# New instruction orders for a four-layer graph kernel, the row of inverse root degrees expected later, and small filler products in two pairs

## The chip, the cores and the metric

The program runs on all 8 cores of one Trainium2 chip, in one launch. Every core works on two of the 16 batch entries and the cores exchange nothing. The metric is the device time of the slowest core in microseconds (us). TensorE is called PE (its weight loads PEld), VectorE DVE, ScalarE ACT, GpSimd POOL, SyncE SP.

## What is computed

The input x is 16 x 512 x 128 and adj is a 512 x 512 matrix. Four layers follow each other, each of them `x = layernorm(x + layer(x))`:

```python
# L0, five times: gated update, m = adj @ h
z = sigmoid(av @ w3.T + u3);  r = sigmoid(av @ w4.T + u3)      # av = [m, m], u3 = h @ u3_w.T + b
h = (1 - z) * h + z * tanh(av @ w5.T + (r * h) @ u5.T)
# L1: relu of x and two hops over adj, times Theta
# L2: attention masked by adj: exp(8*tanh(q k / 8 sqrt(d))) * adj, normalised, times x, times v
# L3: out = x Ws0 + (L x) Ws1 + (2 L L x - x) Ws2 + bias
deg = A.sum(axis=1);  dinv = where(deg > 0, 1 / sqrt(safe), 0)   # A is adj without its diagonal
L = -(dinv[:, None] * A * dinv[None, :])
```

The matrix L depends on adj alone. It is prepared while layer L0 runs and is first used in layer L3.

## The kernel before

**Tiling.** A core holds 2 lanes (batch entries) of 2 halves (256 of the 512 nodes): 4 units, numbered 0 to 3. Units 0 and 1 are lane 0, units 2 and 3 are lane 1. Every large product is made in split precision: an operand becomes a high and a low part, and three products are added. One such product takes a 128 x 128 weight and a 128 x 256 moving operand; it is called a pass here.

**Stages.** X0 loads and transposes x. Then come five times A (m = adj @ h), R (gate r), U (gate z and the new h) and T (transpose back), which are stages 1 to 20; then XA, Y, Z, ZT for layer L1, G, S, SL, VT for L2, and XA, Y, Z, ZT3 for L3, stages 21 to 32. In the first A the matrix adjT arrives in four chunks from HBM: "A in c" needs the high part of chunk c, "A rest c" and "A last" its low part.

**Order.** The four engines run one instruction list each, in order. The lists come from a planner that runs ahead of the launch. `OPS` and `SHARED` hold each operation with an engine, a cost in ns, the signals it waits for, and for what comes from HBM an expected arrival. `PLAN` (by stage, one number for each unit) and `SHARED_PLAN` (one number for each chunk) hold a due time in ns for every operation. `play` simulates the engines: each takes, of the operations that are ready, the one that can start first, and of equals the one due first. `timetable` sorts the starts into the four lists. The planned numbers are never seen by the chip, which waits on semaphores alone, but they decide who stands behind whom. An operation that stands at the head of a list and is not ready holds up everything behind it on that engine.

**Shared operations.** They belong to no unit:

- "adj hi", "adj lo", "diagonal", "degree": adj is split, its diagonal cleared and its rows summed (ACT L842, POOL L1135 and L1153, DVE L983).
- "positive", "safe a", "safe b", "pow", "dinv", "negative": the small steps to dinv (DVE L986 to L1004, POOL L1157).
- "dinv row": SP stores dinv to HBM (L599), waits until it has landed, and loads it back as a row repeated on all 128 partitions (L601). In the plan it is one operation of the engine "dma".
- "lap rows", "lap diagonal", "lap scaled", "lap hi", "lap lo", for four chunks: the matrix L and its split (POOL L1164, POOL L1169, ACT L846, ACT L850, POOL L1160).
- "keep warm": PE multiplies a tile of ones by itself; nothing reads the result. Six products, recorded as 12 PE instructions because 32-bit operands take two. At the very start PE does 7 more of them (L616).

The lists meet the memory system in SP's queue, which issues x of lane 0, the four chunks of adjT, the u weights, x of lane 1, the w weights, biases, qk weights, adj and the late weights, in this order.

Lines of PE that the prediction names: L637 a transpose, L656 and L657 "A in", L653 "A rest", L621 "keep warm", L642 and L643 products with a weight's high and low part. Of ACT: L866 n_hi of X0, L870 and L873 its t_hi and hT, L881 the tanh of R, L862 every plain copy.

Of the kernel before, what the change touches and what calls it, by code (L numbers as in the profile page):

```python
# [22 lines left out]
HALVES = 2  # L23
# [6 lines left out]
for step in range(STEPS):  # L30
# [9 lines left out]
W = 3 * PASS  # L40
# [94 lines left out]
    "G": [("G xv", "pe", 2 * W // 2 + 36, "bank0", "t_lo"),  # L135
# [13 lines left out]
ADJT_AT, U_AT, W_AT, BIASES_AT, QK_AT, LATE_AT = (4600, 7200, 8000, 8900), 9400, 11600, 11800, 12200, 19500  # L149
ARRIVES = {"X0 n_hi": (3900, 10200), "X0 turn": (3900, 10200)}  # L150
SHARED = {}
# [3 lines left out]
SHARED["keep warm", 0] = ("pe", 1340, [], 0)  # L155
# [23 lines left out]
SHARED["dinv row", 0] = ("dma", 5500, [("dinv", 0)], 0)  # L179
# [17 lines left out]
for layer, lo in [(1, "adj lo"), (3, "lap lo")]:  # L197
# [192 lines left out]
def graph():  # L390

    nodes, start = {}, {}
# [841 lines left out]
```

## Time and profile before

| | us |
|---|---|
| time, median of 3 runs | 145.35 (145.06 to 145.45) |
| the profiled execution | 146.78 |
| its span, slowest core (6) | 145.1 |
| spans of the 8 cores | 141.5 to 145.1 |
| PE busy on core 6 | 135.5 (93%) |
| DVE, ACT, POOL busy | 102.4 (71%), 90.1 (62%), 53.8 (37%) |

The span runs from a core's first to its last instruction; the profiled execution's own time is 1.7 us more. All rows are of core 6 where no other core is named. PE is busy nearly everywhere, so that time in which it idles, or runs slowly, is what can be got back.

### The profile page before, as it was taken

How to read it: one execution, taken by the hardware profiler on the slowest of the kernel's cores; microseconds unless marked ns; L12 is line 12 of the kernel's file. 1: busy time of each engine (PE TensorE's matmuls, PEld its weight loads, DVE VectorE, ACT ScalarE, POOL GpSimd, SP SyncE). 2: the span in 40 equal slices, each digit the busy share in tenths (PEclk: the TensorE clock that was granted, in tenths of full speed). 3: DMA queues.
4: the chain of work that ended last, by engine and by line, in shares of the span. 5: the costliest groups of instructions: out<-in, count | busy, mean ns of one | idle time of the engine just before them, and what ended most of it. 6: DMA issues, size and time to landing. Idle time of an engine off the chain costs nothing.

```text
span 145.1 us, 3026 instructions; the slowest of 8 cores (141.5 to 145.1 us)
## 1 busy us (share of the span) xinstructions
PE 135.5 (93%) x1076; PEld 132.7 (91%) x1076; DVE 102.4 (71%) x332; ACT 90.1 (62%) x234; POOL 53.8 (37%) x73
## 2 busy tenths in 40 slices
PE   6899999899999949999999999999989999999950
PEld 6699999899999949999999899999989999999940
DVE  0574799789986915778699988376399677720773
ACT  3765598978687856998684763435775664434220
POOL 1000037977542199979023322411021232330131
PEclk9999999999999995999999999999999999999998
DMA  3999300000000500000000000000000000000022
GB/s 106 257 250 316 143 0 5 0 5 0 0 1 5 72 0 0 2 5 0 0 2 5 2 0 0 5 0 0 0 0 7 0 0 5 0 0 0 5 72 72
DMA packets 2991, 4.86 MB, mean 33 GB/s; under 512 B 544, under 2 KB 1312, under 8 KB 2976
## 3 DMA queue, kind: packets, MB, share of 16 engines
q1 hardware_dynamic: 2976, 4.66, 11.6%
q8 instruction: 9, 0.15, 0.5%
q14 instruction: 6, 0.05, 0.1%
HBM read 4.13 MB, written 0.53 MB: 32 GB/s over the span
## 4 chain that ended last, share of the span: by engine, by line
PE 66%; DVE 14%; ACT 7%; DMA 6%; POOL 2%; issue 2%; POOLq 1%; DVEq 0%; ACTq 0%
PE bank L670 7%; PE bank L664 7%; PE bank L663 7%; PE bank L637 5%; PE bank L812 5%; PE bank L642 4%; PE bank L647 4%; PE bank L643 4%; DMA dinv_scratch<-deg 3%; DMA dinv_row<-dinv_scratch 3%; PE bank L724 3%; PE bank L759 2%; PE bank L758 2%; PE bank L616 2%; PE bank L764 2%; DVE stats L1080 2%
## 5 line engine op out<-in xcount | busy, mean ns | idle before, releaser
L1184 POOL TENSOR_TENSOR rstd<-rstd,neg_half 128x2 f32<-128x2 f32 x16 | 11.2, 702 | 38.8 <-DVE rstd L1089 38.7
L1180 POOL TENSOR_TENSOR t_lo<-hT,t_hi 128x256 fp32r<-128x256 f32 x16 | 11.8, 738 | 15.9 <-ACT t_hi L862 15.9
L663 PE MATMUL bank<-adjT_hi,n_hi 128*128 128x256 f32 x64 | 17.0, 290 | 0.0
L664 PE MATMUL bank<-adjT_lo,n_hi 128*128 128x256 f32 x64 | 17.0, 289 | 0.0
L1018 DVE TENSOR_TENSOR n_lo<-bank,n_hi 128x256 fp32r<-128x256 f32 x24 | 10.0, 420 | 9.4 <-ACT n_hi L862 9.2
L862 ACT ACTIVATE n_hi<-bank 128x256 fp32r<-128x256 f32 x24 | 9.2, 389 | 7.1 <-PE bank L759 5.4
L1018 DVE TENSOR_TENSOR q_lo<-bank,q_hi 128x256 fp32r<-128x256 f32 x24 | 10.1, 419 | 4.0 <-ACT q_hi L862 3.6
L670 PE MATMUL bank<-adjT_hi,n_lo 128*128 128x256 f32 x64 | 12.7, 291 | 0.0
L664 PEld LDWEIGHTS bank<-adjT_lo,n_hi 128*128 128x128 f32 x64 | 12.5, 196 | 0.0
L663 PEld LDWEIGHTS bank<-adjT_hi,n_hi 128*128 128x128 f32 x64 | 12.4, 194 | 0.0
L642 PE MATMUL bank<-m_hi,w_hi 128*128 128x256 f32 x40 | 11.7, 297 | 0.0
L637 PE MATMUL bank<-ident,hT 128*128 128x128 f32 x56 | 10.7, 276 | 0.8 <-DVE hT L1055 0.4
L643 PE MATMUL bank<-m_hi,w_lo 128*128 128x256 f32 x40 | 11.1, 284 | 0.0
L647 PE MATMUL bank<-m_lo,w_hi 128*128 128x256 f32 x40 | 10.8, 287 | 0.0
L862 ACT ACTIVATE q_hi<-bank 128x256 fp32r<-128x256 f32 x24 | 9.2, 385 | 2.5 <-DVE bank L1038 1.3
L1018 DVE TENSOR_TENSOR m_lo<-bank,m_hi 128x256 fp32r<-128x256 f32 x20 | 8.3, 420 | 3.3 <-ACT m_hi L862 3.2
L888 ACT ACTIVATE bank<-bank,bias 128x256 f32<-128x256 f32 x20 | 8.8, 447 | 2.9 <-PE bank L724 2.8
L881 ACT ACTIVATE bank<-bank,bias 128x256 f32<-128x256 f32 x20 | 9.0, 450 | 2.4 <-PE bank L647 2.0
L862 ACT ACTIVATE m_hi<-bank 128x256 fp32r<-128x256 f32 x20 | 7.6, 386 | 4.0 <-PE bank L670 2.8
L670 PEld LDWEIGHTS bank<-adjT_hi,n_lo 128*128 128x128 f32 x64 | 10.0, 198 | 0.0
L892 ACT ACTIVATE v_buf<-bank,bias 128x256 f32<-128x256 f32 x20 | 9.4, 477 | 0.6 <-PE bank L647 0.5
L1038 DVE SCALAR_TENSOR_TENSOR bank<-bank,hT 128x256 f32<-128x256 f32 x20 | 8.6, 429 | 1.6 <-ACT bank L881 1.4
(155 smaller groups left out, 486.8 us busy)
## 6 DMA issues: line engine op xcount, KB each, us to landing
At_f<-adjT SPq DMA_DIRECT2D x4, 256.0 KB, 5.1
A_f<-adj SPq DMA_DIRECT2D x1, 1024.0 KB, 10.5
late_raw<-late_w SPq DMA_DIRECT2D x1, 576.0 KB, 11.4
x_in<-x SPq DMA_DIRECT2D x2, 256.0 KB, 5.1
out<-x_nat SPq DMA_DIRECT2D x4, 128.0 KB, 1.7
w_raw<-w_w SPq DMA_DIRECT2D x1, 384.0 KB, 7.4
dinv_row<-dinv_scratch SPq DMA_DIRECT2D x1, 256.0 KB, 4.3
u_raw<-u_w SPq DMA_DIRECT2D x1, 128.0 KB, 6.5
```

The costliest lines, as they stand in the source:

```text
L637: mm = pe.transpose(bank0[u][:, c * P:(c + 1) * P], src(c), ident[:])
L642: pe.matmul(dst, w_hi[:, w, :], mv_hi, start=start, stop=False)
L643: pe.matmul(dst, w_lo[:, w, :], mv_hi, start=False, stop=False)
L647: return pe.matmul(dst, w_hi[:, w, :], mv_lo, start=False, stop=stop)
L663: pe.matmul(b1, n_hi[k][:, c, :], mat_hi[:, c, own], start=start and c == 0, stop=False)
L664: pe.matmul(b1, n_hi[k][:, c, :], mat_lo[:, c, own], start=False, stop=False)
L670: mm = pe.matmul(b1, n_lo[k][:, c, :], mat_hi[:, c, own], start=False, stop=c == C - 1)
L862: act.activation(dst, src, ACT.Copy).then_inc(sig[signal][u], 1)
L892: act.activation(v_buf[u][:], b1, ACT.Tanh, bias=bias[:, BV:BV + 1]).then_inc(sig["v_tanh"][u], 1)
L1018: dve.tensor_tensor(dst, src, hi.bitcast(F32), ALU.subtract).then_inc(sig[signal][u], 1)
L1180: pool.tensor_tensor(t_lo[k][:, own], hT[u][:], t_hi[k][:, own].bitcast(F32), ALU.subtract)\
L1184: pool.tensor_tensor(rstd[u][:, 1, :], rstd[u][:, 0, :], neg_half[:, 0:HC], ALU.pow)\
```

## The change

- Expected arrivals in the plan are new: chunks of adjT, u, w, biases, qk, the late group, and x of both lanes.
- The planned cost of "dinv row" goes from 5500 to 9100 ns, that of "G xv" from 396 to 620 ns. The operations themselves are the same.
- "keep warm" was one operation of six products between "A rest0" of lane 0 and "X0 turn" of lane 1. Now it is two operations of two products each: one between "X0 turn" and "A in0" of lane 0, the other where the old one was.
- All due times in `PLAN` and `SHARED_PLAN` are new, and with them the order on each engine.

```diff
-    "G": [("G xv", "pe", 2 * W // 2 + 36, "bank0", "t_lo"),
+    "G": [("G xv", "pe", 620, "bank0", "t_lo"),
...
-ADJT_AT, U_AT, W_AT, BIASES_AT, QK_AT, LATE_AT = (4600, 7200, 8000, 8900), 9400, 11600, 11800, 12200, 19500
-ARRIVES = {"X0 n_hi": (3900, 10200), "X0 turn": (3900, 10200)}
+ADJT_AT, U_AT, W_AT, BIASES_AT, QK_AT, LATE_AT = (5200, 6900, 7700, 8900), 9500, 12300, 12700, 13300, 21800
+ARRIVES = {"X0 n_hi": (4300, 10400), "X0 turn": (4300, 10400)}
...
-SHARED["keep warm", 0] = ("pe", 1340, [], 0)
+SHARED["keep warm", 0] = ("pe", 640, [], 0)
+SHARED["keep warm", 1] = ("pe", 640, [], 0)
...
-SHARED["dinv row", 0] = ("dma", 5500, [("dinv", 0)], 0)
+SHARED["dinv row", 0] = ("dma", 9100, [("dinv", 0)], 0)
...
 PLAN = {
...
-    18: (66895, 69829, 75771, 76245), }, "R r_tanh": { 2: (14859, 15459, 16299, 21128),
-    6: (26342, 28813, 32914, 33514), 10: (40324, 39844, 46935, 48740), 14: (53236, 53952, 60410, 62119),
+    18: (67232, 70145, 76407, 75933), }, "R r_tanh": { 2: (15077, 15557, 16517, 21000),
+    6: (26372, 26852, 33182, 34982), 10: (40136, 42032, 46802, 48417), 14: (54050, 55499, 61176, 62105),
...
-    8: (32147, 35239, 39484, 42409), 12: (46407, 46671, 52972, 56275), 16: (59839, 61075, 67030, 69769), },
+    8: (32055, 35627, 39872, 42677), 12: (46150, 48775, 53176, 54928), 16: (60392, 61841, 67592, 69721), },
...
-    0: (6050, 6385, 11494, 14119), }, "X0 turn": { 0: (3900, 4065, 10242, 10407), }, "XA hi0": {
+    0: (6714, 7049, 11958, 13050), }, "X0 turn": { 0: (4300, 4465, 10400, 10685), }, "XA hi0": {
...
 SHARED_PLAN = {
...
-    "degree": (25935, 28220, 31379, 34764,), "diagonal": (24720, 27500, 30280, 33060,), "dinv": (37984,),
-    "dinv row": (38084,), "keep warm": (6540,), "lap diagonal": (46094, 48984, 51874, 56094,),
-    "lap hi": (48220, 51523, 55448, 59055,), "lap lo": (54064, 57434, 58824, 60214,),
-    "lap rows": (44484, 46734, 49624, 52514,), "lap scaled": (47293, 50559, 54574, 57823,), "negative": (38419,),
...
+    "degree": (28275, 31940, 34215, 35380,), "diagonal": (27020, 31220, 33300, 34660,), "dinv": (40072,),
+    "dinv row": (40172,), "keep warm": (4630, 7204,), "lap diagonal": (51782, 54672, 57562, 61082,),
+    "lap hi": (54408, 56995, 60656, 63601,), "lap lo": (59752, 61722, 64452, 65842,),
+    "lap rows": (50172, 52422, 55312, 58202,), "lap scaled": (53440, 56121, 59475, 62727,), "negative": (42083,),
...
-        nodes["keep warm", 0][2].append((u, at["A rest0", 1]))
-        nodes[HALVES + u, at["X0 turn", 0]][2].append(("keep warm", 0))
+        nodes["keep warm", 0][2].append((u, at["X0 turn", 0]))
+        nodes[u, at["A in0", 1]][2].append(("keep warm", 0))
+        nodes["keep warm", 1][2].append((u, at["A rest0", 1]))
+        nodes[HALVES + u, at["X0 turn", 0]][2].append(("keep warm", 1))
...
-FILLS = 6
+FILLS = 2, 2
...
-                    for n in range(FILLS):
+                    for n in range(FILLS[c]):
                         pe.matmul(bank0[HALVES + n % HALVES][:, 0:P], ones[:], ones[:], start=True, stop=True)
```

Some places in the new order, read from all the new due times. "A last", the last operation of the first A, of unit 0 is due at 10565 and its copy "A m_hi" at 11014, ahead of t_hi and hT of lane 1 on ACT. On ACT "lap scaled" of chunk 0 stood right behind "R r_tanh" of stage 10, unit 2 (46935 before). Between these two there are now 13 operations of the units: q_hi and r_tanh of R, z_tanh and v_tanh of U, m_hi of the next A, t_hi and n_hi of T. On POOL "lap rows" of chunk 0 now stands behind "T t_lo" of stage 12, units 0 and 1 (45962 and 48587), where it stood ahead of both. "T t_lo" of stage 16, unit 0, is due at 63052, its t_hi at 60085, and the "R u3 lo" on PE that reads it at 65310. "w sums" is due at 12300 and "qk" on PE at 13730 (16342 before). "v lo" moves from 21336 to 26725, "XA hi0" of layer 3 is due at 110225 at the earliest.

## Rows read from the trace of the kernel before

**Rows 1.** Spans of two of the eight cores, with mean granted TensorE clock.
```profile
core 0: 141.5 us, clock 0.989
core 6: 145.1 us, clock 0.984
```

**Rows 2.** The page's 40 slices of 3.6 us: PE busy and PE's granted clock.
```profile
PE   6899999899999949999999999999989999999950
...
PEclk9999999999999995999999999999999999999998
```

**Rows 3.** Timeline of ACT on core 6, 49.9 to 53.3 us: start, duration, operation, idle before.
```profile
49.93 0.46 ACT L881 ACTIVATE bank<-bank,bias 128x256 f32<-128x256 f32 x1
52.55 0.72 ACT L846 ACTIVATE A_f<-A_f,deg 128x512 f32<-128x512 f32 x1 [2.17 <-POOL A_f L1169]
```

**Rows 4.** Timeline of PE on core 6, 51.3 to 54.0 us.
```profile
51.34 0.40 PE L670 MATMUL bank<-adjT_hi,n_lo 128*128 128x256 f32 x2
53.60 0.39 PE L642 MATMUL bank<-q_hi,w_hi 128*128 128x256 f32 x1 [1.86 <-ACT q_hi L862]
```

**Rows 5.** Timelines of DVE, SP and POOL on core 6: from dinv to the first chunk.
```profile
41.08 0.16 DVE L1000 TENSOR_TENSOR deg<-deg 128x4 f32<-128x4 f32 x1
...
41.27 0.33 SPq L599 DMA_DIRECT2D dinv_scratch<-deg  x1
45.92 0.33 SPq L601 DMA_DIRECT2D dinv_row<-dinv_scratch  x1
...
50.29 1.55 POOL L1164 TENSOR_TENSOR A_f<-At_f,dinv_row 128x512 f32<-128x512 f32 x1 [4.93 <-DMA dinv_row<-dinv_scratch]
```

**Rows 6.** Core 6 by windows: length; PE, PEld, DVE, ACT, POOL busy; clock; DMA.
```profile
54.90:58.35 3.45, 3.45 (x19) 3.45 (x18) 1.94 (x5) 2.50 (x7) 3.45 (x5) 0.51 0.00 0
```

**Rows 7.** Core 0, PE alone, by windows: length, PE busy, clock, DMA.
```profile
50.00:53.00 3.00, 1.73 (x14) 1.00 0.00 0
53.00:56.00 3.00, 3.00 (x28) 1.00 0.00 0
```

**Rows 8.** Core 5's timelines of SP, POOL and ACT: the same steps.
```profile
39.33 0.33 SPq L599 DMA_DIRECT2D dinv_scratch<-deg  x1
...
49.15 1.51 POOL L1164 TENSOR_TENSOR A_f<-At_f,dinv_row 128x512 f32<-128x512 f32 x1 [5.72 <-DMA dinv_row<-dinv_scratch]
...
51.38 0.72 ACT L846 ACTIVATE A_f<-A_f,deg 128x512 f32<-128x512 f32 x1 [2.93 <-POOL A_f L1169]
```

**Rows 9.** Timeline of PE on core 6, 4.4 to 12.9 us.
```profile
4.47 1.11 PE L637 MATMUL bank<-ident,x_in 128*128 128x128 f32 x4
6.15 0.58 PE L656 MATMUL bank<-adjT_hi,n_hi 128*128 128x256 f32 x1 [0.56 <-ACT adjT_hi L824]
...
7.60 2.76 PE L621 MATMUL bank<-ones 128*128 128x128 f32 x12
10.01 0.56 PE L656 MATMUL bank<-adjT_hi,n_hi 128*128 128x256 f32 x1
10.37 0.38 PE L657 MATMUL bank<-adjT_hi,n_lo 128*128 128x256 f32 x1
10.59 0.29 PE L656 MATMUL bank<-adjT_hi,n_hi 128*128 128x256 f32 x1
10.71 0.28 PE L657 MATMUL bank<-adjT_hi,n_lo 128*128 128x256 f32 x1
...
12.26 0.60 PE L637 MATMUL bank<-ident,x_in 128*128 128x128 f32 x4
```

**Rows 10.** Timeline of ACT on core 6: x of lane 1, and what follows.
```profile
10.27 0.72 ACT L866 ACTIVATE n_hi<-x_in 128x256 fp32r<-128x256 f32 x2
12.68 0.38 ACT L873 ACTIVATE hT<-bank 128x256 f32<-128x256 f32 x1 [1.69 <-PE bank L637]
```

**Rows 11.** Core 0, timeline of PE: transposes of lane 1.
```profile
10.81 0.66 PE L637 MATMUL bank<-ident,x_in 128*128 128x128 f32 x4
```

**Rows 12.** A DMA issue: size, median us from issue to landing.
```profile
w_raw<-w_w SPq DMA_DIRECT2D x1, 384.0 KB, 7.4
```

More of the change, by code:

```diff
@@ L221 @@
 PLAN = {
[82 rows of a table removed]
-    23: (80211, 81507, 89223, 90519), 31: (115649, 118006, 127333, 125227), }, "norm moments": {
-    20: (71627, 75216, 80944, 81606), 24: (88548, 90538, 98838, 99500), 28: (104347, 108806, 114759, 117496),
-    32: (128533, 126687, 131865, 131006), }, "norm n_hi": { 20: (74012, 77391, 83264, 85112),
-    28: (106740, 111412, 117112, 119794), }, "norm n_lo": { 20: (74489, 77868, 83862, 85589),
-    28: (107217, 111889, 117589, 120271), }, "norm normed": { 20: (73187, 76656, 82455, 84472),
@@ L309 @@
-    24: (90026, 92032, 100328, 101520), 28: (106062, 110511, 116472, 119154), 32: (129765, 128021, 133430, 132238),
-    }, "norm rstd": { 20: (72337, 75926, 81704, 83192), 24: (89050, 91040, 99598, 100790),
-    28: (105332, 109781, 115261, 118424), 32: (129035, 127189, 132700, 131508), }, "norm stats": {
-    20: (71115, 74704, 80224, 81094), 24: (88036, 89641, 98080, 98988), 28: (103292, 108294, 114247, 116984),
-    32: (127636, 126175, 131353, 130494), }, "norm summed": { 20: (70653, 74034, 79762, 80609),
@@ L314 @@
-    24: (87574, 89179, 97618, 98503), 28: (102525, 107527, 113480, 115832), }, "norm var_eps": {
-    20: (72112, 75701, 81479, 82967), 24: (88825, 90815, 99373, 100250), 28: (105107, 109556, 115036, 118199),
-    32: (128810, 126964, 132142, 131283), },
[82 rows of a table added]
+    23: (80373, 81669, 89385, 90681), 31: (116891, 117291, 125573, 126869), }, "norm moments": {
+    20: (71789, 75378, 81824, 81674), 24: (90708, 87990, 96522, 99113), 28: (107169, 108806, 113649, 118428),
+    32: (129625, 126281, 132942, 132083), }, "norm n_hi": { 20: (74160, 77553, 84936, 84089),
@@ new lines @@
+    28: (109648, 111613, 116035, 120300), }, "norm n_lo": { 20: (74637, 78030, 85458, 84758),
+    28: (110363, 112090, 116512, 120777), }, "norm normed": { 20: (73349, 76818, 84296, 83449),
+    24: (91940, 89222, 97754, 100631), 28: (108956, 110973, 115280, 119660), 32: (130857, 127817, 134507, 133315), },
+    "norm rstd": { 20: (72499, 76088, 82869, 82199), 24: (91210, 88492, 97024, 99901),
+    28: (108184, 109693, 114151, 118930), 32: (130127, 126783, 133777, 132585), }, "norm stats": {
+    20: (71277, 74866, 81289, 80904), 24: (90196, 87478, 96010, 98601), 28: (106657, 108086, 113137, 117916),
@@ L317 @@
+    32: (129113, 125769, 132430, 131571), }, "norm summed": { 20: (70815, 74196, 80569, 80164),
+    24: (89734, 87016, 95548, 97313), 28: (105417, 107319, 112370, 117149), }, "norm var_eps": {
+    20: (72274, 75863, 82101, 81974), 24: (90985, 88267, 96799, 99676), 28: (107959, 109468, 113926, 118705),
+    32: (129902, 126558, 133219, 132360), },
 }
 SHARED_PLAN = {
-    "adj hi": (20608, 22679, 23352, 25329,), "adj lo": (22600, 25380, 28160, 30940,),
-    "adjT hi": (4778, 7200, 8000, 8900,), "adjT lo": (5450, 7872, 8672, 9572,), "biases": (12579,),
@@ L321 @@
-    "degree": (25935, 28220, 31379, 34764,), "diagonal": (24720, 27500, 30280, 33060,), "dinv": (37984,),
-    "dinv row": (38084,), "keep warm": (6540,), "lap diagonal": (46094, 48984, 51874, 56094,),
-    "lap hi": (48220, 51523, 55448, 59055,), "lap lo": (54064, 57434, 58824, 60214,),
-    "lap rows": (44484, 46734, 49624, 52514,), "lap scaled": (47293, 50559, 54574, 57823,), "negative": (38419,),
[3 rows of a table removed]
+    "adj hi": (22031, 22815, 23642, 24426,), "adj lo": (24900, 27680, 29800, 31880,),
+    "adjT hi": (5442, 6900, 7700, 8900,), "adjT lo": (6114, 7572, 8372, 9572,), "biases": (13385,),
```

162 rows, old and new, of tables (PLAN, SHARED_PLAN) are left out of this document.

## The prediction

> **What bounds the kernel now.** I read the table of busy times first: PE is busy for 135.5 of 145.1 us on the slowest core, more than 30 us ahead of DVE. Then the 40 slices [rows 2]: PE stands at nine tenths almost everywhere, except at the start, at the end and in the fifteenth slice (50.8 to 54.4 us), where it shows 4. One slice later the granted clock shows 5. So PE is the bound, and there is one hole, with slow work behind it. The third view is the list of all cores: the spans differ by 3.6 us although every core does the same work [rows 1].
>
> The timelines around the hole say what it is. ACT finishes a tanh that began at 49.93 and is next to run "lap scaled" of chunk 0 (L846). That operation begins at 52.55, after 2.17 us of idling for POOL [rows 3]. Behind it in ACT's list stands a q_hi, and PE waits 1.86 us for just that q_hi [rows 4]. POOL had its own wait: "lap rows" begins at 50.29, 4.93 us after POOL ran out of other work, when the row of dinv lands [rows 5]. So the chain is dinv, store, load, rows, diagonal, ACT, and only then the work of the units. Nothing of layer L3 is needed at that time; PE starves because of the order of the list alone.
>
> The planner explains the size. It had dinv at 37.984 and "lap scaled" at 47.293, 9.31 us apart. On the chip dinv began at 41.08 and the chain to "lap scaled" took 52.55 - 41.08 = 11.47 us [rows 3, 5]. The rest of the plan was late by a constant amount: dinv by 3.10, the tanh of stage 10 unit 2 (planned at 46.935) by 2.99. 11.47 - 9.31 = 2.16, the wait of ACT to the hundredth. Core 5 tests this: its chain from the store to "lap rows" took 9.82 us where core 6 took 9.02 [rows 5, 8], 0.80 more, and its ACT waited 2.93 where 2.16 + 0.80 = 2.96 is expected [rows 8].
>
> Behind the hole, between 54.90 and 58.35, the granted clock is 0.51, the lower level (1.2 GHz) of the two [rows 6]. At the start of the kernel two successive passes begin 0.22 us apart at 10.37 and 0.12 us apart at 10.59 [rows 9], which is the same step, there upward. Core 0 idles 1.27 us at the same place and keeps clock 1.00 [rows 7]. It has the shortest span.
>
> **The change part by part: the row.** The new plan has dinv at 40.072 and "lap scaled" at 53.440, 13.37 us apart, with 13 operations of the units moved ahead of it on ACT. The chip's chain is unchanged at 11.47 us, so that "lap scaled" should be ready 13.37 - 11.47 = 1.90 us before ACT comes to it (1.10 on core 5). No wait is left if the lateness of the plan is again constant between the two. What the hole gives back on core 6 is PE's idle time, 1.86 us [rows 4], and the slow stretch: 3.45 us at clock 0.51 [rows 6], of which 3.45 x 0.49 = 1.69 is the most it can give. Its 19 recorded passes at 0.12 would need 2.28, and 3.45 - 2.28 = 1.17 is the least, since passes cut by its edges are counted whole. I take 1.5, nearer to the clock's figure. Gain: 3.4 us on core 6 and only 1.27 us on core 0 [rows 7].
>
> What is late next: the four chunks on ACT and POOL move 5 to 6 us back in the plan. Their last step is due at 65.8 and its first reader, "XA hi0" of layer 3, at 110.2. That cover of more than 40 us makes the delay free. On POOL the row's wait now has "T t_lo" of stage 12, units 0 and 1, ahead of it instead of behind. SP issues the same two transfers in the same order; its next work is the output at the end. The tightest place behind the chunks is "T t_lo" of stage 16 unit 0: due at 63.05, with 0.7 us of work and 0.3 us to the reader it is ready at 64.1 for a product due at 65.3. I cost it at nothing; without that 1.2 us of slack PE would lose microsecond for microsecond.
>
> **The fillers.** The old six products occupy PE from 7.60 to 10.01, 2.41 us for 12 recorded instructions, 0.20 each [rows 9]. Two products are four instructions, 0.80 us. The first pair falls between the transposes, whose successor could start at about 5.2, and "A in0", which starts at 6.15 after 0.56 us of idling for adjT [rows 9]. 5.2 + 0.8 = 6.0, so it is hidden; without that gap it would cost 0.8. The second pair ends at 7.60 + 0.80 = 8.40, where the old fillers ended at 10.01. "A in1" can follow, for it waits for nothing there. 16 passes stand before the transposes of lane 1. At the slow pace of 0.22 nine of them fit between 8.40 and 10.37, where core 6 went over to the fast pace [rows 9]; seven more at 0.12 end at 11.2. The transposes began at 12.26 [rows 9]. Gain 1.06 us. x of lane 1 is there at 10.27 [rows 10], so the most it can be is 12.26 - 10.4 = 1.86, if the clock rises earlier. On core 0, where x came late, transposes began at 10.81 already [rows 11]: gain 0. Below, bound of a loss: if the clock rises only when the 16 passes are over, they end at 8.40 + 16 x 0.22 = 11.92, still 0.3 early, and each further slow microsecond costs 0.45. I take 1.0, between 0 and 1.9.
>
> Here a rule of the chip bears on it. What the rows show: PE was at work from 1.1 us on with one gap of 0.56 us, and the spacing of the passes halves at 10.6 [rows 9]. The Trainium skill, "TensorE: Matmul & The Clock Gate", part 1 on the HAM clock gate, holds that the default state is throttled and sustained activity releases it; by that rule closing the 0.56 us gap favours an early rise, while fewer fillers and waits for adjT chunks speak against it. By the first the sum would be 0.8 us lower, by the second up to 1.5 us higher.
>
> **Everything else that is ordered anew.** ACT now stands in front of "A m_hi" of unit 0 before t_hi and hT of lane 1. It needs "A last" of unit 0, one pass behind the first transposes. Before, ACT idled 1.69 us at this place anyway [rows 10]. "w sums" and "qk" wait for weights; w lands 7.4 us after its issue [rows 12], which SP makes at 4.1 us, so at 11.5, and the new plan expects it at 12.3; qk is the second issue behind it and is expected at 13.3. DVE's "v lo" leaves the place beside POOL's "adj lo"; I take nothing for it. "G xv" costs what it cost: 620 is a number of the planner. All other orders are permutations of the same work on an engine with nine tenths of load. The new plan is neither better nor worse in what it can show me, so 0, with 0.6 us either way.
>
> **Sum.** Core 6: 145.1 - 1.86 - 1.5 - 1.0 = 140.7. Core 0: 141.5 - 1.27 - 0 = 140.2. So the cores come together and the slowest is at about 140.7. With the 1.7 us around the span the profiled execution would take 142.4, against 146.78, 4.4 less. The median before is 145.35, 1.4 under the profiled execution. If that is an offset of profiling the median falls by all of 4.4, to 140.9. If it is instead that the slowest core usually loses less in the hole (core 0 shows how little it can be), only 3.0 to 3.2 remain: 142.3. I lean to the second and say 142.0.
>
> **Rivals.** First, the clock at the start: with fewer fillers PE idles for chunks 2 and 3 and stays at the lower level for some 3.4 us longer, as behind the old hole [rows 6]. Against it: 16 passes fill the time until x comes. Price 1.5 and the 1.0 not gained: 142.0 + 2.5 = 144.5; half of it, the gain alone lost, 143.0.
>
> Second, the new order has a hole of its own, at a place where the planner's costs are wrong as they were for the row. One such hole with slow work behind it costs what the old one did, 3.4 us at most, mostly less: 144.0 to 145.4. For it: the old plan had one such hole in 140 us. Against it: the plan's lateness stayed within 0.1 us from dinv to the tanh before the hole [rows 3, 5].
>
> Third, the change doesn't do what it says: ACT still waits at L846, because the plan's lateness shrinks between 40 and 53 us or DVE brings dinv late. It needs 1.9 us of that; each further microsecond gives one back. Time 143.5 to 145.
>
> Fourth, slower: the row lands later than on any core seen, because the store and the load lengthen once the cores, now in step, issue them together. The two legs took 4.6 and 4.4 us on core 6 [rows 5]. A loss begins when the sum grows by more than the 1.9 of slack and the 3.4 + 1.0 gained elsewhere are spent, thus at about 15 us where 9.0 was seen; then ACT, POOL's t_lo and PE stall in turn: 147.
>
> **How the numbers follow.** Forecast 142.0 with 0.68, its own range 140.5 to 143.3. Clock at the start 0.10 (143.0 to 144.5). A new hole 0.12 (144.0 to 145.4, a third of it within the bound). Still waiting 0.05. Slower 0.05. A difference below 0.3%, 0.44 us, is about what a measurement of this kernel can't tell from none. Faster takes 0.68 + 0.10 + 0.07 + 0.03 = 0.88, the same 0.06, slower 0.06. The range of 8 in 10 reaches down to 140.4, the full difference and the early clock in part, and up to 144.6.
>
> **What would show it.** Right: PE's slice 15 at 9 and no clock below 9 behind it; L846 without an idle time before it; "lap rows" still waiting for the row, about 9 us after the store; L621 in two groups of four instructions near 5.2 and 7.6; transposes of lane 1 near 11.2 on core 6; cores within 1 us of each other. Wrong: ACT idle before L846, a clock dip in any other slice, passes 0.22 us apart beyond 10.4 us, or PE idle for a named release that it did not have.

## The result and the profile after

The changed kernel takes 141.22 us (median of 4, 141.12 to 141.89) against 145.2 us, ratio 0.9735, 95% interval 0.970 to 0.977: 4.0 us less. The forecast was 142.0. In some of the runs below an execution fell in a slower state of the chip (one execution of 157 to 159 us in three of the kernels, two of 146.5 to 147.0 in each 13 of the kernel before), which the ratios leave out and the medians don't.

All cores, with the mean granted clock, in the profiled execution of 141.21 us; [rows 1] answers to it.

```profile
core 0: 138.9 us, clock 0.991
core 1: 139.1 us, clock 0.999
core 2: 138.5 us, clock 0.995
core 3: 139.3 us, clock 1.000
core 4: 139.5 us, clock 0.990
core 5: 138.9 us, clock 0.996
core 6: 139.2 us, clock 0.996
core 7: 138.7 us, clock 0.990
```

The spans lie within 1.0 us, where they lay 3.6 us apart. The 40 slices of the slowest core, number 4, answer to [rows 2]:

```profile
PE   6989999999999999999999999999999999999950
...
PEclk9999999999999999999999999999999999999995
```

The hole in the fifteenth slice is gone and no clock digit falls before the end. The 8 of slice 8 (25 to 29 us) is gone as well, and the 8 near 107 us; a new 8 stands in slice 3. The place of the old hole, first ACT, then POOL, then SP of core 4. They answer to [rows 3, 5]; the program's lines have moved by 3, so that L846 is L849 and L1164 is L1167.

```profile
54.06 0.39 ACT L865 ACTIVATE n_hi<-bank 128x256 fp32r<-128x256 f32 x1
54.32 0.73 ACT L849 ACTIVATE A_f<-A_f,deg 128x512 f32<-128x512 f32 x1
54.94 0.45 ACT L884 ACTIVATE bank<-bank,bias 128x256 f32<-128x256 f32 x1
```

```profile
49.51 0.74 POOL L1183 TENSOR_TENSOR t_lo<-hT,t_hi 128x256 fp32r<-128x256 f32 x1 [1.94 <-ACT t_hi L865]
50.21 1.56 POOL L1167 TENSOR_TENSOR A_f<-At_f,dinv_row 128x512 f32<-128x512 f32 x1
51.84 0.61 POOL L1172 TENSOR_SCALAR_AFFINE_SELECT A_f<-A_f 128x512 f32<-128x512 f32 x1
```

```profile
41.10 0.33 SPq L602 DMA_DIRECT2D dinv_scratch<-deg  x1
44.90 0.33 SPq L604 DMA_DIRECT2D dinv_row<-dinv_scratch  x1
```

ACT runs "lap scaled" between two operations of the units, without idling. The first chunk was ready on POOL at 52.45, 1.9 us earlier: the slack of 1.90 that the prediction read from the two plans. From the store to "lap rows" it is 9.11 us; POOL did not wait for the row here, but came to "lap rows" straight from t_lo.

The start, PE on core 4, answers to [rows 9]:

```profile
4.25 1.06 PE L640 MATMUL bank<-ident,x_in 128*128 128x128 f32 x4
5.11 1.06 PE L624 MATMUL bank<-ones 128*128 128x128 f32 x4
6.30 0.58 PE L659 MATMUL bank<-adjT_hi,n_hi 128*128 128x256 f32 x1
6.68 0.38 PE L660 MATMUL bank<-adjT_hi,n_lo 128*128 128x256 f32 x1
6.90 0.28 PE L659 MATMUL bank<-adjT_hi,n_hi 128*128 128x256 f32 x1
7.02 0.28 PE L660 MATMUL bank<-adjT_hi,n_lo 128*128 128x256 f32 x1
7.13 0.40 PE L656 MATMUL bank<-adjT_lo,n_hi 128*128 128x256 f32 x2
7.37 0.60 PE L624 MATMUL bank<-ones 128*128 128x128 f32 x4
8.57 0.38 PE L659 MATMUL bank<-adjT_hi,n_hi 128*128 128x256 f32 x1 [0.59 <-ACT adjT_hi L827]
...
10.88 0.38 PE L640 MATMUL bank<-ident,x_in 128*128 128x128 f32 x2
```

Spacings go from 0.22 us (6.68 to 6.90) to 0.12 us (6.90 to 7.02): the fast pace is there 3.7 us earlier than on core 6 before (core 6 itself has it at 6.37 now). PE now idles 0.59 us for a chunk instead, and the transposes of lane 1 begin at 10.88, the latest of the eight cores; the earliest are at 9.95.

### The profile page after: what moved, and what is told of

The parts are those of the page before. It is cut to its first block, busy times and chain, and to the rows that moved or that the text cites. A ratio compares the mean times of both kernels' runs of the same rounds, so it can differ in the third digit from the quotient of the medians.

```text
span 139.5 us, 3018 instructions; the slowest of 8 cores (138.5 to 139.5 us)
## 1 busy us (share of the span) xinstructions
PE 132.5 (95%) x1072; PEld 129.8 (93%) x1072; DVE 102.5 (73%) x332; ACT 90.8 (65%) x234; POOL 53.7 (38%) x73
## 4 chain that ended last, share of the span: by engine, by line
PE 82%; DVE 7%; DMA 4%; ACT 2%; issue 1%; SPq 1%; POOLq 1%; POOL 0%; DVEq 0%
PE bank L666 10%; PE bank L667 10%; PE bank L673 10%; PE bank L650 6%; PE bank L645 6%; PE bank L646 6%; PE bank L640 6%; PE bank L815 5%; DMA At_f<-adjT 4%; PE bank L727 4%; PE bank L762 3%; PE bank L761 3%; PE bank L767 2%; PE bank L803 1%; PE bank L656 1%; PE bank L659 1%
## 5 line engine op out<-in xcount | busy, mean ns | idle before, releaser
L1187 POOL TENSOR_TENSOR rstd<-rstd,neg_half 128x2 f32<-128x2 f32 x16 | 11.2, 699 | 40.0 <-DVE rstd L1092 40.0
L1183 POOL TENSOR_TENSOR t_lo<-hT,t_hi 128x256 fp32r<-128x256 f32 x16 | 11.8, 738 | 31.3 <-ACT t_hi L865 31.3
L667 PE MATMUL bank<-adjT_lo,n_hi 128*128 128x256 f32 x64 | 16.5, 282 | 0.0
L673 PE MATMUL bank<-adjT_hi,n_lo 128*128 128x256 f32 x64 | 12.2, 287 | 0.0
L667 PEld LDWEIGHTS bank<-adjT_lo,n_hi 128*128 128x128 f32 x64 | 12.2, 190 | 0.0
L673 PEld LDWEIGHTS bank<-adjT_hi,n_lo 128*128 128x128 f32 x64 | 9.5, 189 | 0.0
L1053 DVE SCALAR_TENSOR_TENSOR bank<-bank,v_buf 128x256 f32<-128x256 f32 x20 | 8.6, 431 | 1.0 <-ACT v_buf L895 0.5
```

The source lines that it names most:

```text
L667: pe.matmul(b1, n_hi[k][:, c, :], mat_lo[:, c, own], start=False, stop=False)
L673: mm = pe.matmul(b1, n_lo[k][:, c, :], mat_hi[:, c, own], start=False, stop=c == C - 1)
L1183: pool.tensor_tensor(t_lo[k][:, own], hT[u][:], t_hi[k][:, own].bitcast(F32), ALU.subtract)\
L1187: pool.tensor_tensor(rstd[u][:, 1, :], rstd[u][:, 0, :], neg_half[:, 0:HC], ALU.pow)\
```

## The experiments

Each kernel was timed beside the kernel before. Two readings of each core serve below: the start of the lane 1 transposes (its *turn*), and the span less that start, which is what everything behind the first load takes. For the kernel before the latter is 130.1 to 130.7 us on cores 0, 1 and 7 and 132.8 to 133.5 on the five cores with a slow stretch.

**The row alone.**

```diff
 (kernel before)
-SHARED["dinv row", 0] = ("dma", 5500, [("dinv", 0)], 0)
+SHARED["dinv row", 0] = ("dma", 9100, [("dinv", 0)], 0)
```

> The kernel before with the planned cost of the row of dinv at 9100 ns and nothing else; all lists stay as they were up to the lap chunks. If the hole behind L846 is the main cause: no wait of ACT at L846, no slow stretch of PE, 2.2 to 3.4 us less, 141.9 to 143.1. If it is the new due times everywhere that matter (rival), this alone gives under 1 us, above 144.3.

Measured: 143.74 against 145.3 us, ratio 0.989 (0.982 to 0.996). No core waits at L846 and none has a slow stretch. The span less the turn is 129.9 to 130.0 us on every core; spans are 140.2 to 142.1. The time gained 1.6 us, less than the 2.2 expected at least, for two reasons. The slowest core is now one whose start was late, core 7, with its turn at 12.16 us and a span of 142.1. And the new planned cost sorts the lists of all four engines anew behind the first lap chunk, which costs every core 0.7 us between 74 and 97 us (the table further down). Core 7's PE at the start:

```profile
6.64 0.58 PE L656 MATMUL bank<-adjT_hi,n_hi 128*128 128x256 f32 x1 [1.33 <-ACT adjT_hi L824]
...
8.09 2.33 PE L621 MATMUL bank<-ones 128*128 128x128 f32 x12
10.17 0.36 PE L656 MATMUL bank<-adjT_hi,n_hi 128*128 128x256 f32 x1
...
12.16 0.60 PE L637 MATMUL bank<-ident,x_in 128*128 128x128 f32 x4
```

**The fillers alone.**

```diff
 (kernel before)
-FILLS = 6
+FILLS = 2, 2
-    "dinv row": (38084,), "keep warm": (6540,), "lap diagonal": (46094, 48984, 51874, 56094,),
+    "dinv row": (38084,), "keep warm": (4230, 6540,), "lap diagonal": (46094, 48984, 51874, 56094,),
```

The lines on "keep warm" in `SHARED`, `graph` and `shared` are changed as in the change.

> The kernel before with the fillers in two pairs and nothing else; no other entry of any list moves. My step of 1.0 us: 144.3, with PE's transposes of lane 1 near 11.2 us instead of 12.3 where the clock rose late, and the wait at L846 unchanged at about 2.2 us, because the chain of dinv moves forward with the rest. Rival: fewer fillers leave the clock at its lower level longer, transposes no earlier than 12 us and a time of 145.3 or more.

Measured: 145.0 against 145.3 us, ratio 0.9968 (0.9928 to 1.0007): nothing that can be told from zero, where I expected 1.0. The turns are earlier, 10.21 to 11.13 us (10.30 to 12.26 before). The wait at L849 (L846 by the lines of the kernel before) is still there on all cores, 0.98 to 2.16 us. Two cores decide. Core 0 and core 1, the windows behind the hole (length, PE busy and instructions, granted clock):

```profile
core 0 of [0, 1, 2, 3, 4, 5, 6, 7], span 143.4 us
...
54.00:57.00 3.00, 3.00 (x18) 0.57 0.00 0
```

```profile
core 1 of [0, 1, 2, 3, 4, 5, 6, 7], span 141.8 us
...
54.00:57.00 3.00, 3.00 (x28) 1.00 0.00 0
```

Their turns are 10.57 and 10.60 and PE idled 1.84 and 1.78 us in the hole, yet one has 18 instructions in a window where the other has 28, and a span longer by 1.6 us. Core 4 idled 1.78 us like core 1 and has the slow stretch like core 0. These cores came to the hole alike; the slow stretch is a second price, and it makes the slowest of eight cores slow even when most go free of it. In the two fastest of the ten executions, 143.23 and 143.68 us, no core has a mean clock under 0.988. (The Trainium skill, "TensorE: Matmul & The Clock Gate", part 1, calls the number of slow matmuls at a start run-variable, since the monitor runs freely. At the start of the kernel before the fast pace begins at 6.1 to 6.2 us on three cores and at 9.9 to 10.6 us on five, which agrees; that two like cores part behind a hole is of the same kind.)

**Both.** The two edits together, on the kernel before with its arrivals and due times.

> The kernel before with both edits, old arrivals and old due times. If the two steps add up and the new due times are worth nothing: within 0.4 us of the changed kernel, 141.0 to 141.7. If the new due times have a part of their own: 142 or more.

Measured: 142.82 against 145.3 us, ratio 0.984 (0.979 to 0.988). Together they bring 2.5 us, more than 1.6 + 0.3, since each alone leaves some core with the other's loss. The span less the turn is 129.9 to 130.0 us on all cores; for the changed kernel it is 128.5 to 128.8. So the remaining 1.6 us between 142.82 and 141.22 is for the most part not the start: on top of the two edits the new arrivals and due times are worth 1.3 us of span on every core. My sum had them at 0.

**The six fillers back in the changed kernel.**

```diff
 (changed kernel)
-FILLS = 2, 2
+FILLS = 0, 6
```

> The changed kernel with no first pair and six products in the second place, as before the change. My step of 1.0 us: 142.2. If the fillers are worth nothing once x of lane 1 bounds the start: 141.3.

Measured: 142.64 against 145.3 us, ratio 0.982 (0.978 to 0.987), 1.4 us slower than the changed kernel. Cores 0, 2, 4 and 7 have turns at 11.84 to 12.38 and spans of 140.5 to 141.0; the other four have turns at 10.28 to 10.63 and spans of 139.0 to 139.3. Behind the turn nothing differs (128.5 to 128.7 us). Core 2, PE:

```profile
7.75 2.76 PE L624 MATMUL bank<-ones 128*128 128x128 f32 x12
10.17 0.56 PE L659 MATMUL bank<-adjT_hi,n_hi 128*128 128x256 f32 x1
10.53 0.34 PE L660 MATMUL bank<-adjT_hi,n_lo 128*128 128x256 f32 x1
10.71 0.28 PE L659 MATMUL bank<-adjT_hi,n_hi 128*128 128x256 f32 x1
```

Twelve filler instructions at the slow pace fill 2.4 us in which chunks of adjT were ready. On the four cores with an early turn the fast pace is there at 6.1 to 6.5 us, on the other four at 10.05 to 10.71.

The first pair decides this. Take as the onset of the fast pace the first pass that is followed by the next after 0.12 us. In the three kernels with six products in the second place and no first pair (the kernel before, the row alone, this one) 13 of 24 cores have it at 5.8 to 6.5 us and 11 at 9.9 to 10.7. In the seven kernels with a first pair all 56 cores have it at 5.7 to 7.3. Up to the second place the changed kernel and this one differ in nothing but the pair. Why the pair does it is not shown: up to 0.7 us of idling is left between it and the first pass of adjT on some of these cores, and the pace rises there too.

**Without the second pair.**

```diff
 (changed kernel)
-FILLS = 2, 2
+FILLS = 2, 0
```

> The changed kernel without the second pair: the 0.4 to 0.8 us of fillers between A rest0 and A in1 go. If the clock needs them it rises later and transposes of lane 1 begin at 11 us or later on some core, 141.6 to 142.5. If x of lane 1 and the chunks bound the start: 141.2, the same.

Measured: 141.24 against 145.16 us, ratio 0.974 (0.968 to 0.981): the same as the changed kernel, though one of the four executions took 142.24, with a core at 140.5 us and a mean clock of 0.979 that no trace shows. Turns are 9.84 to 10.96 us, and the fast pace is there at 6.0 to 7.1 us on all cores. Core 4, the latest, shows the two things that now bound the start:

```profile
10.06 0.39 PE L659 MATMUL bank<-adjT_hi,n_hi 128*128 128x256 f32 x1 [0.24 <-ACT adjT_hi L827]
...
10.96 0.44 PE L640 MATMUL bank<-ident,x_in 128*128 128x128 f32 x2 [0.16 <-DMA x_in<-x]
```

PE waits for the last chunk, then for x of lane 1. The second pair fills time and nothing else.

**The row undone in the changed kernel.**

```diff
 (changed kernel)
-SHARED["dinv row", 0] = ("dma", 9100, [("dinv", 0)], 0)
+SHARED["dinv row", 0] = ("dma", 5500, [("dinv", 0)], 0)
```

> The changed kernel with the planned cost of the row back at 5500 ns and the same due times: L849 of chunk 0 stands ahead of about ten operations of ACT again. The planner then has the lap chain 3.6 us earlier, 1.9 - 3.6 = -1.7: ACT waits about 1.7 us for POOL, PE idles 1 to 1.5 us, with a slow stretch on some cores, 143.5 to 144.5. If the new due times shield PE from the row anyway: 141.3.

Measured: 144.95 against 145.16 us, ratio 0.994 (0.989 to 0.999). One planned number gives back 3.7 of the 4.0 us. L849 of chunk 0 waits on all cores, 1.05 to 2.58 us. That is worse than the 143.5 to 144.5 expected. The slow stretch came on the core with the longest wait, core 5, whose span is 143.2 while the others are at 140.4 to 141.7; and on the seven others the stretch around the hole loses 0.8 us more than PE's idle time in it (core 1: 34.7 us where the changed kernel has 33.2, for an idle time of 0.63). Core 5's PE and its window:

```profile
53.17 0.58 PE L645 MATMUL bank<-q_hi,w_hi 128*128 128x256 f32 x1 [2.16 <-ACT q_hi L865]
```

```profile
54.00:57.00 3.00, 3.00 (x18) 0.60 0.00 0
```

So the row's planned time is the largest part, with the new due times (3.7) as with the old (2.2, from 145.0 to 142.82), and the good due times don't shield PE from it.

**Where the 1.3 us of the due times are.** Apart from the fillers all kernels run the same number of instructions on PE. So one can take two of them by number, here by the changed kernel's 1072 and counted back from the last, and time the stretch between their starts in each kernel. The figures are in us, from the PE timelines of all eight cores; where one figure stands the eight cores agree within 0.1. The columns are kernels described above and, as "v hi at 26" and "late stages", the two that follow.

| PE's instructions | before | row alone | both | v hi at 26 | late stages | row undone | changed |
|---|---|---|---|---|---|---|---|
| 160th to 200th | 5.3 | 5.3 | 5.3 | 4.7 | 5.3 | 4.7 | 4.7 |
| 200th to 300th | 11.8 | 11.8 | 11.8 | 12.2 | 11.8 | 11.8 | 11.8 |
| 300th to 580th (the hole) | 34.1 to 37.5 | 33.1 | 33.1 | 33.1 | 33.1 | 34.7 to 37.4 | 33.2 |
| 580th to 740th | 19.9 | 20.6 | 20.6 | 20.6 | 20.7 | 19.9 | 19.9 |
| 740th to 900th | 19.2 | 19.2 | 19.2 | 19.2 | 19.9 | 19.1 | 19.1 |

"Both" and the changed kernel differ by 0.6 us in the first row, by 0.7 in the fourth and by 0.1 in the last. But the kernel before passes the fourth as fast as the changed kernel. There the new due times gain nothing on it; they avoid what the row's edit costs with the old ones. Core 0, PE from the 580th to the 740th, of the kernel before, the row alone, "both" and the changed kernel (length, PE busy and instructions, clock):

```profile
76.03:95.94 19.91, 19.85 (x162) 1.00 0.00 1
75.60:96.25 20.65, 20.46 (x162) 1.00 0.00 1
74.10:94.74 20.64, 20.46 (x163) 1.00 0.01 1
73.46:93.41 19.95, 19.89 (x163) 1.00 0.00 1
```

PE is called busy nearly all the time in all four: small waits between instructions don't show as idle time.

The first place is where DVE's "v lo" stood beside POOL's "adj lo". "Both", core 0, POOL, DVE and PE:

```profile
21.60 1.29 POOL L1138 TENSOR_TENSOR adj_lo<-A_f,adj_hi 128x512 fp32r<-128x512 f32 x1 [0.26 <-ACT adj_hi L845]
```

```profile
21.73 1.30 DVE L971 TENSOR_TENSOR v_lo<-late_raw,v_hi 128x128 fp32r<-128x128 f32 x1
```

```profile
24.75 0.44 PE L640 MATMUL bank<-ident,hT 128*128 128x128 f32 x2 [0.39 <-DVE hT L1058]
```

The edit, on top of both:

```diff
-SHARED["v hi", 0] = ("act", 170, [], LATE_AT)
+SHARED["v hi", 0] = ("act", 170, [], 26000)
```

> The kernel before with the row at 9100 and the fillers in two pairs, and v hi and v lo planned for 26 us instead of 20.4 and 21.3, so that v lo no longer stands beside POOL's first adj lo. Both edits alone gave 142.82. If v lo makes the 0.4 us of PE's idling near 25 us: that idling gone, 142.3 to 142.5. If the idling comes from something else there: 142.8.

Measured: 142.82 against 145.16 us, ratio 0.984 (0.978 to 0.990), the same median as without it. PE's idling at 24.75 is gone, and with it 0.6 us from the 160th to the 200th instruction, so that the cause was named rightly. But "v lo" now stands beside another "adj lo" of POOL (26.44 to 27.73), and from the 200th to the 300th 0.4 us are lost again:

```profile
27.10 0.78 DVE L971 TENSOR_TENSOR v_lo<-late_raw,v_hi 128x128 fp32r<-128x128 f32 x1
```

So the span less the turn fell from 130.0 to 129.8 us only (129.7 to 129.8 on the eight cores), and the latest turn (11.24) hid that in this median. In the changed kernel, where "v lo" takes 0.34 us on core 0, the place is worth its 0.6.

The second place, the 580th to the 740th, is the end of L0 and the layer norm behind it. To find whether the late stages' own order makes the difference there, I put the changed kernel's due times of stages 20 to 32 on top of both edits.

> The kernel before with the row at 9100 and the fillers in two pairs, and the changed kernel's due times for stages 20 to 32 only. PE's lead by count of instructions grew by about 0.9 us between 72 and 83 us. If the order of layer norm and XA work there is the cause: 141.8 to 142.1. If the late stages only inherit a lead made before: 142.8.

Measured: 143.59 against 145.16 us, ratio 0.989 (0.984 to 0.994), 0.8 us *slower* than without them. The theory fell: the late stages' due times are no gain on the old early stages. From the 580th to the 740th PE takes 20.7 us, as in "both", and from the 740th to the 900th it loses 0.7 more. On core 0 it idles most between 100 and 110 us:

```profile
100.00:110.00 10.00, 9.06 (x77) 1.00 0.01 2
```

where "both" has 9.61 and the changed kernel 10.00 us busy. So the 0.7 us of the fourth row come in with the row's edit on the old due times, and the late due times by themselves don't take them away. Which entries of the lists make them was not tried and stays open.

## Why the prediction was right, and where it missed

**The hole and its cause** were right: no wait at the old L846, "lap scaled" ready 1.9 us ahead, no slow stretch. With the row undone the wait is back. One sign did not come. "Lap rows" was to wait for the row still, about 9 us after the store, and on no core of the changed kernel does POOL wait for it. From the store it is 9.11 us on seven cores and 9.17 on the eighth, whether the load is issued 1.4 or 4.1 us behind the store. This is the time of POOL's own list. That it is near the 9.02 of core 6 before is luck, as is in part the slack of 1.9 us that rests on it; it shows only that the row had landed by then.

**What the hole was worth.** On the profiled core 6 I gave 1.86 + 1.5 = 3.4 us. From the 300th to the 580th instruction that core's PE took 36.7 us before and 33.2 after, 3.5 less. The slow stretch is 1.5 of it: from the 380th to the 580th the five cores with it took 25.0 to 25.1 us, the three without 23.6. For the median the row alone brought 1.6, because the slowest core is then one that starts late and because the edit costs 0.7 us further on, and its removal from the otherwise finished kernel costs 3.7. So the median shows no single size for the term. The sum by core had the first reason in it (core 6 loses at both places, core 0 at one), but the prediction did not say what one edit alone would leave.

**The start.** I took 1.0 and 11.2 us for the transposes on core 6, on the case that the fast pace stays where it was. It came at 6.37 us there, at 6.90 on the slowest core, and core 6's transposes begin at 10.59. That is the "clock rises earlier" bound of 1.86, of which 1.67 was seen on core 6. So the step named the right place and mis-sized it: the 1.0 was to come from fewer fillers at an unchanged pace, and what came was a pace that rises 4 us earlier. Undone it costs 1.4. The rule of the Trainium skill, "TensorE: Matmul & The Clock Gate", part 1, that sustained activity releases the clock, pointed to the right side here. The rival with a clock that rises later did not come on any core.

Core 0 was read wrongly too. I wrote that x came late there and took a gain of 0. Its transposes at 10.81 show no wait for x [rows 11]. They were early because its fast pace was, at 6.19 us, which two rows of the kernel before show:

```profile
6.19 0.28 PE L657 MATMUL bank<-adjT_hi,n_lo 128*128 128x256 f32 x1
6.31 0.28 PE L656 MATMUL bank<-adjT_hi,n_hi 128*128 128x256 f32 x1
```

In the changed kernel its transposes begin at 10.19, 0.6 us earlier.

**Everything else ordered anew: the step that failed.** I wrote that the other orders are permutations of the same work and took 0, with 0.6 either way. Against the kernel before they are worth 0.7 us on core 6: 0.6 from the 160th to the 200th instruction and 0.1 elsewhere. Against the two edits alone they are worth 1.3 on every core, since the row's edit with the old due times costs 0.7 of its own. The 0.6 were in my hands: "v lo" was named, and PE's idling behind it stood in the trace, and I took nothing for it.

**The sum** gave core 6 a span of 140.7 us and it has 139.2: 0.7 more at the start, 0.7 from the due times, 0.1 more from the hole. Core 0 was given 140.2 and has 138.9. **The step to the median** hid most of it. Of the two readings offered, the first (an offset of profiling) was wrong: in every execution of both kernels the time is 1.67 to 1.85 us above the slowest span, in the profiled one as in the timed ones, and the changed kernel's profiled execution, 141.21, is at its median. The kernel before usually has its slowest core at 143.5 us, where the profiled execution had 145.1. The second reading gave the 3.0 to 3.2 from the same sum, and the measured 4.0 is that plus 0.9 of the 1.5 that the sum lacked. That the forecast is only 0.8 off is in part luck: the sum took too little off, and the kernel before in its usual execution had less to lose than in the profiled one.

**The rivals.** No hole of its own, no wait left, nothing slower.

## What to carry to other kernels

Compare a plan with a trace by differences between two planned points, not by absolute times: a constant lateness is harmless, and the place where the difference changes is a wrong cost. Where the slowest of many cores counts, tabulate every loss by core before adding, because removing one only shows the core with the next. In-order lists that keep an engine at nine tenths still hold a per cent in waits too small to be listed: time the same numbered instructions in all kernels, the one before the change among them, since a difference between two later kernels can be a loss of the one as well as a gain of the other.

## What the runs showed of the hardware that was not expected

PE's clock can part two cores that idle alike: 1.84 and 1.78 us of idling, granted clock 0.57 and 1.00 in the same three microseconds behind it, 1.6 us of span. At the start it parts cores too: in the kernel before PE's pace doubles at 6.1 to 6.2 us on three cores and at 9.9 to 10.6 on five. And a DVE subtraction of 128 x 128 elements took 1.30 us beside a POOL operation on a tile of 128 x 512, while its neighbours of twice the size, which have an operand in a bank, took 0.42. Begun at 27.10 in the middle of such a POOL operation it took 0.78; both times it ended 0.14 to 0.15 us behind the end of the POOL operation. The row's two transfers share their time oddly: before, the second was issued 1.4 us behind the first on cores 0, 2, 5 and 7 and 3.3 to 4.7 behind it on the others, and store to "lap rows", which waited for the row on all eight, took 7.9 to 9.8 us on the ones and 8.1 to 9.1 on the others. A plan needs the sum of the two, which is what the new 9100 is near to.
